# Expert stage of a vision block: three weight buffers filled from SyncE, rounding on ScalarE, spread threshold tests, 384-column second-layer products

## The chip, the cores and the metric

The kernel runs on one core of one Trainium2 chip. The metric is the device time of one execution in microseconds; lower is better.

## The reference

64 images become 197 tokens of 192 channels each (patch embedding, layer norm), pass causal attention with rotary turns, and then two sets of four experts. What the changed code computes is the last part:

```python
def _ffn(x, W1, b1, W2, b2):                 # 192 -> 768 -> 192
    return gelu(x @ W1 + b1) @ W2 + b2       # exact gelu
pc = softmax(h @ Wsc + bsc)                  # "common" experts, 4
route_c, pmax_c = argmax(pc), max(pc)
dropped = rank of the token in its expert by pmax_c >= N // 4
common = sum over e of (route_c == e) * _ffn(h, W1c[e], b1c[e], W2c[e], b2c[e])
unique = the same with Wsu, W1u, ... (4 "unique" experts)
out = h1 + common * scale_c + dropped * unique * scale_u
```

So each token goes through one common expert, and the tokens that overflow their expert's capacity of 3152 go through one unique expert too.

## The kernel before

The program has three stages. `attention` does all up to the layer norm before the experts and writes the tokens to DRAM, sorted by common expert. `common` runs the common experts over 53 tiles of 256 sorted tokens; in the same loop it finds which tokens overflow and makes a list of them. `unique` runs the unique experts over the listed tokens (19 tiles or so) and adds into the output.

All order is written by hand: each engine has its own instruction stream, an iteration `k` of `body(k)` per tile, and waits on semaphores. In `common`, iteration k does on TensorE (PE): `turn(k-1)` (four transposes into a PSUM bank), `layer1(k-2)` (30 products of 256 columns in three blocks), `layer2(k-3)` (36 products of 192 columns). Every float32 operand is split in a rounded part ("hi") and the rest ("lo"), and a product is hi*hi + hi*lo + lo*hi (`split3`, lines 174 to 176). ScalarE (ACT) does `x_hi` (rounds the transposed tile), `gelus` (six activations). VectorE (DVE) does `x_lo` (the rest of the tile), `parts` (for each of three blocks: round the activations, L1753, and subtract, L1755), `result` (L1766 to L1771: add bias, scale, add the residual). GpSimd (POOL) scatters the results to `out`. SyncE (SP) loads the tiles' rows, five buffers deep.

Weights of an expert (w1 of 1.57 MB, w2 of 1.18 MB) have two buffers, used by tiles of even and odd number. ACT issues their loads: `weights1(k-1)`, `weights2(k-1)` and `biases(k-1)` stand in ACT's stream around `x_hi` and `gelus`. A load is skipped by a condition (`cond=new`) where the buffer holds the expert already; the two values for each load are read from a table in SBUF into registers (L1675). `biases` waits for `ydone`, the end of `result(k-3)` in the same iteration.

Beside the tiles runs a search for the score threshold of each expert: 26 tests (`BISECT`), each one `count_above` on DVE (compare 100x512 scores, L1790; reduce, L1792), one product `count` on PE, and `narrow` on DVE. Four are done ahead of the loop (`EARLY`); then two in each of iterations 0 to 10. From `LATE` = 11 on `late(k - LATE)` does one step per iteration of working out the list; GpSimd then writes the list with 100 indirect scatters of 128 entries, `PLACES` = 4 per iteration (`place_rows`, L1571) from iteration 23.

`unique` has the same engine streams in a loop of run-time length, with its weight loads on ACT too.

Of the kernel before, what the change touches and what calls it, by code (L numbers as in the profile page):

```python
# [34 lines left out]
T = 100  # L35
# [35 lines left out]
FOLD_AT = LATE + 10  # L71
PLACE_FROM = FOLD_AT + 2
PLACES = 4
# [1346 lines left out]
def table_flags(dve, link, plan, n):  # L1420
# [12 lines left out]
    link(dve.tensor_tensor(flag[:, 2:TABLE], expert[:, 2:TABLE], expert[:, 0:TABLE - 2], ALU.not_equal))  # L1433
# [6 lines left out]
def common(nc, sb, sem, psum, identity, plan, sorted_rows, unique_list, w_parts, b1, b2, out):  # L1440
# [5 lines left out]
    with ExitStack() as own:  # L1446
# [12 lines left out]

        rows = [buf(f"rows{i}", [128, 2, ROW]) for i in range(DEEP)]  # L1460
        w1b, w2b = two("w1", [128, Q1, 2, WC], F32R), two("w2", [128, Q2, 2, WC], F32R)
        b1b, b2b = two("b1", [128, FT]), two("b2", [128, C])
# [6 lines left out]
        above, work = buf("above", [T, NT, EXPERTS]), buf("work", [T, NT, EXPERTS])  # L1469
        mask16 = buf("mask16", [T, NT, EXPERTS], BF16)  # L1470
# [6 lines left out]
        stepv = buf("stepv", [T, 1])  # L1477
# [9 lines left out]
        w1_loaded, w2_loaded, bias_loaded = (twos(n) for n in ("w1_loaded", "w2_loaded", "bias_loaded"))  # L1487
        turned, xhi, xlo, l1, gelu, ahi, alo, l2 = (
            sem(n) for n in ("turned", "xhi", "xlo", "l1", "gelu", "ahi", "alo", "l2"))
        ysummed, ydone = sem("ysummed"), sem("ydone")  # L1490
# [7 lines left out]
        l2_bank = [psum[:, 4 + i, 0:C] for i in range(2)]  # L1498
# [8 lines left out]
        def landed(eng, s, n, per):  # L1507

            if n >= 0:
                eng.wait_ge(s[n % 2], per * (n // 2 + 1))  # L1510
# [9 lines left out]
        with nc.Block() as block:  # L1520
            @block.sync
            def _(sp):
# [14 lines left out]

                def body(k):
                    load_rows(tile(k))
                    if k == 2:  # L1540
                        sp.wait_ge(empty_set, 2)
                        sp.dma_start(unique_list.rearrange("(p n) o -> p (n o)", p=128), empty[:]).then_inc(list_set, 16)
                        fold_rows(0, ids[:])
                    if k == FOLD_AT:
                        sp.wait_ge(pos_ready, 1)
                        fold_rows(1, pos_u[:])
                run(body)
                for i in range(2):
                    sp.wait_ge(w1_loaded[i], 16 * ((TILES_C + 1 - i) // 2))
                    sp.wait_ge(w2_loaded[i], 16 * ((TILES_C + 1 - i) // 2))  # L1550
                    sp.wait_ge(bias_loaded[i], 32 * ((TILES_C + 1 - i) // 2))

            @block.gpsimd
            def _(pool):
# [20 lines left out]
                def body(k):  # L1575
                    scatter(tile(k - 4))
                    for t in range(PLACES * (k - PLACE_FROM), PLACES * (k - PLACE_FROM + 1)):
                        if 0 <= t < SCATTERS:
# [10 lines left out]
            def _(pe):  # L1589
# [11 lines left out]
                def layer1(n, k):  # L1601
# [6 lines left out]
                    w, x_, low = w1b[n % 2], xt[n % 2], xt_lo[n % 2]  # L1608
# [11 lines left out]
                def layer2(n, k):  # L1620
# [7 lines left out]
                    for f in (2 * k, 2 * k + 1):  # L1628
                        q, at = divmod(f * C, WC)
                        w = [w2b[p][:, q, a, at:at + C] for a in range(2)]  # L1630
# [13 lines left out]

                def prefix(n):
# [6 lines left out]
                def body(k):  # L1652
                    turn(tile(k - 1))
                    layer1(tile(k - 2), 0)
                    if EARLY + 2 * k < BISECT:
                        count(EARLY + 2 * k)
                    if k == LATE + 1:
                        count(BISECT)
                    if k in (LATE + 2, LATE + 7):
                        prefix((k - LATE) // 5)  # L1660
# [12 lines left out]
            def _(act):  # L1673
                def entry(n, column, most):
                    return act.value_load(table[0:1, n + column * TABLE:n + column * TABLE + 1], min_val=0, max_val=most)  # L1675

                def weights1(n):

                    if n is None:
                        return  # L1680
                    e, new, p = entry(n, 1, ALL_E - 1), entry(n, 2, 1) > 0, n % 2
                    since(act, l1, 3 * n - 3)
                    act.dma_start(w1b[p][:].bitcast(F32).rearrange("p q a n -> p q (a n)"),
                                 w_parts[bass.ds(e * QE, Q1)].rearrange("q p n -> p q n"), cond=new)\
                        .then_inc(w1_loaded[p], 16)

                def weights2(n):

                    if n is None:
                        return  # L1690
                    e, new, p = entry(n, 1, ALL_E - 1), entry(n, 2, 1) > 0, n % 2
                    since(act, l2, n - 1)
                    act.dma_start(w2b[p][:].bitcast(F32).rearrange("p q a n -> p q (a n)"),
                                 w_parts[bass.ds(e * QE + Q1, Q2)].rearrange("q p n -> p q n"), cond=new)\
                        .then_inc(w2_loaded[p], 16)

                def biases(n):
                    if n is None:
                        return
                    e, new, p = entry(n, 1, ALL_E - 1), entry(n, 2, 1) > 0, n % 2  # L1700
                    since(act, ydone, n - 1)
                    act.dma_start(b1b[p][:], b1[bass.ds(e, 1)].rearrange("e p n -> (e p) n"), cond=new)\
                        .then_inc(bias_loaded[p], 16)
# [597 lines left out]
```

## Time and profile before

| | us |
|---|---|
| median of 3 runs (lowest, highest) | 2280.63 (2276.98, 2286.22) |
| the profiled execution | 2288.61 |
| its span, first to last instruction | 2286.9 |
| `attention` and clearing its semaphores | 0 to 1475 |
| `common`, iterations 0 to 10 (threshold tests) | 1475 to 1642.4 |
| `common`, iterations 11 to 18 (early steps of the list) | 1642.4 to 1712.9 |
| `common`, iterations 19 to 52 | 1712.9 to 2036.4 |
| `common`, last tiles | 2036.4 to 2060.3 |
| `unique` from its first transposes | 2086.5 to 2287 |

Over the span PE is busy 80%, DVE 67%, ACT 43% and POOL 53%. The busy shares are means over stages, so the table above, cut at the first transposes of an iteration, is what to go by. The mean granted PE clock is 0.90 of full speed.

### The profile page before, as it was taken

The numbers are of one execution on the slowest core, as the hardware profiler recorded it, in microseconds if no ns is written. First come the engines' busy times: TensorE is split into PE (matmuls) and PEld (weight loads), VectorE is DVE, ScalarE is ACT, GpSimd is POOL, SyncE is SP. The second block draws the span as 40 slices with busy tenths as digits, with TensorE's granted clock in tenths as the row PEclk, the third lists the DMA queues.
The fourth block names the chain that finished last, engine by engine and source line by source line (L and its number), as shares of the span: only waits on it lengthen the run. The fifth ranks groups of instructions, "written<-read, shape, count | busy, mean of one in ns | idle before, by whom it ended". The sixth has DMA issues, their size and how long they took to land. (4 is left out here: it accounts for less than half of the span.)

```text
span 2286.9 us, 54320 instructions
## 1 busy us (share of the span) xinstructions
PE 1828.2 (80%) x18557; PEld 1643.3 (72%) x18557; DVE 1532.7 (67%) x3836; ACT 977.1 (43%) x2042; POOL 1215.3 (53%) x1593
## 2 busy tenths in 40 slices
PE   2799989989889889889898885056799889893886
PEld 2688868777777777777777764055798878883876
DVE  3578877777777777777777764265678556662564
ACT  2356656656556556556555542011232223231222
POOL 3456656767757767666667634201123656622553
PEclk9799989989989989989999975568899999996998
DMA  2446555656656656666666543531122542414542
GB/s 89 116 140 177 167 150 174 202 166 198 206 153 201 202 159 202 188 181 189 183 189 203 157 120 104 175 108 39 47 72 79 169 161 73 166 54 161 129 106 49
DMA packets 175345, 331.82 MB, mean 145 GB/s; under 512 B 53105, under 2 KB 120666, under 8 KB 175092
## 3 DMA queue, kind: packets, MB, share of 16 engines
q1 hardware_dynamic: 132372, 247.84, 37.0%
q0 software_dynamic: 25696, 40.79, 6.6%
q10 hardware_dynamic: 17024, 39.96, 5.1%
q8 instruction: 143, 2.34, 0.4%
q14 instruction: 110, 0.90, 0.1%
HBM read 374.57 MB, written 124.64 MB: 218 GB/s over the span
## 5 line engine op out<-in xcount | busy, mean ns | idle before, releaser
L1077 DVE TENSOR_REDUCE s_row_max<-psum 100x4 f32<-100x800 f32 (+2 forms) x320 | 282.7, 900 | 71.5 <-PE psum L653 70.1
L1561 POOL DMA_INDIRECT out_rows<-s_c_y,s_c_idx_out x106 | 104.3, 984 | 355.6 <-DVE s_c_y L1771 335.5
L897 ACT ACTIVATE s_p_k<-psum 100x800 f32<-100x800 f32 (+2 forms) x320 | 240.7, 777 | 83.6 <-PE psum L681 83.6
L1323 POOL TENSOR_SCALAR_AFFINE_SELECT s_p_k<-s_p_k 100x400 f32<-100x400 f32 (+2 forms) x320 | 193.9, 616 | 141.7 <-ACT s_p_k L897 141.6
L174 PE MATMUL psum<-s_w_hi,s_n1t_hi 128*100 128x384 f32 (+1 forms) x512 | 170.0, 332 | 104.1 <-DVE s_n1t_lo L1041 93.3
L174 PE MATMUL psum<-s_wemb_hi,s_x_hi 128*100 128x192 f32 x768 | 209.9, 273 | 37.5 <-DVE s_x_lo L972 34.4
L1288 POOL TENSOR_TENSOR s_rstd<-s_var_eps,s_minus_half 100x2 f32<-100x2 f32 x192 | 135.5, 706 | 188.9 <-DVE s_var_eps L1022 187.8
L1712 ACT CAST s_c_xt<-psum 128x512 fp32r<-128x512 f32 x53 | 31.1, 586 | 414.1 <-issue 274.6
L175 PE MATMUL psum<-s_wemb_lo,s_x_hi 128*100 128x192 f32 x768 | 204.2, 266 | 0.0
L176 PE MATMUL psum<-s_wemb_hi,s_x_lo 128*100 128x192 f32 x768 | 203.7, 265 | 0.0
L174 PE MATMUL psum<-s_c_w,s_c_act_hi 128*128 128x192 f32 x636 | 178.6, 281 | 21.2 <-DVE s_c_y L1771 21.2
L174 PEld LDWEIGHTS psum<-s_w_hi,s_n1t_hi 128*100 128x100 f32 x512 | 89.4, 175 | 124.8 <-DVE s_n1t_lo L1041 102.7
L175 PE MATMUL psum<-s_c_w,s_c_act_hi 128*128 128x192 f32 x636 | 176.3, 277 | 0.0
L176 PE MATMUL psum<-s_c_w,s_c_act_lo 128*128 128x192 f32 x636 | 176.0, 277 | 0.0
L174 PEld LDWEIGHTS psum<-s_wemb_hi,s_x_hi 128*100 128x100 f32 x768 | 137.7, 179 | 45.3 <-issue 32.2
L1313 POOL TENSOR_TENSOR s_qk_rot<-s_roped 100x192 f32<-100x192 f32 x256 | 162.6, 663 | 10.2 <-DVE s_roped L1053 10.2
L175 PE MATMUL psum<-s_w_lo,s_n1t_hi 128*100 128x384 f32 (+1 forms) x512 | 159.4, 311 | 0.0
L1353 POOL DMA_INDIRECT sorted_rows<-s_stage,s_pos_common x128 | 132.0, 1031 | 51.3 <-issue 33.1
L176 PE MATMUL psum<-s_w_hi,s_n1t_lo 128*100 128x384 f32 (+1 forms) x512 | 159.1, 311 | 0.0
L1053 DVE TENSOR_TENSOR s_roped<-psum,s_turns 100x768 f32<-100x768 f32 x128 | 122.5, 957 | 42.9 <-PE psum L176 38.3
L1723 ACT ACTIVATE s_c_act<-psum,s_c_b 128x256 f32<-128x256 f32 x318 | 124.2, 487 | 63.1 <-PE psum L1617 49.5
L174 PEld LDWEIGHTS psum<-s_c_w,s_c_act_hi 128*128 128x128 f32 x636 | 124.0, 195 | 27.0 <-DVE s_c_y L1771 27.0
(259 smaller groups left out, 6316.3 us busy)
## 6 DMA issues: line engine op xcount, KB each, us to landing
s_c_w<-w_parts ACTq DMA_DIRECT2D x53, 1536.0 KB
s_c_w<-w_parts ACTq DMA_DIRECT2D x53, 1152.0 KB
s_x_in<-in_x SPq DMA_DIRECT2D x64, 600.0 KB, 7.9
s_u_w<-w_parts ACTq DMA_DIRECT2D x19, 1536.0 KB
s_q_stack<-qk_dram SPq DMA_DIRECT2D x384, 75.0 KB
s_k_stack<-qk_dram SPq DMA_DIRECT2D x384, 75.0 KB
s_c_rows<-sorted_rows SPq DMA_DIRECT2D x53, 452.0 KB, 3.4
expert_in<-s_packed SPq DMA_DIRECT2D x64, 353.1 KB
```

The costliest lines, as they stand in the source:

```text
L174: eng.matmul(out, a_hi, b_hi, start=first, stop=False)
L175: eng.matmul(out, a_hi, b_lo, start=False, stop=False)
L176: return eng.matmul(out, a_lo, b_hi, start=False, stop=last)
L897: ins = act.activation(dst.rearrange("p (s a) q -> p a s q", a=2), t_banks[:, :, at0:at0 + (b - a) * n].rearrange("p a (s q) -> p a s q", ...
L1053: dve.tensor_tensor(roped[t][:].rearrange("p a (x n) -> p a x n", n=CH), src.unsqueeze(1).to_broadcast([T, 2, parts, CH]), turns_sb[:, t]. ...
L1077: ins = dve.tensor_reduce(rmax[at.u % 2][:, t, 0:HEADS].rearrange("p (a s) -> p a s", a=2)[:, :, a:b], s_banks[:, :, at0:at0 + (b - a) * n ...
L1288: pool.tensor_tensor(rstd[n][:], var_eps[n][:], half[:], ALU.pow).then_inc(root_done[n], 1)
L1313: ins = pool.tensor_tensor(dst[:, :, a], r[:, 0, :, a], r[:, 1, :, 1 - a], ALU.add)
L1323: ins = pool.affine_select(out=d, in_=d, compare_op=ALU.is_ge, fill=0.0, base=0, pattern=[[0, 2 * (b - a)], [1, T]], channel_multiplier=-1)
L1353: pool.indirect_dma_start(sorted_rows, bass.IndirectOffsetOnAxis(ap=plan["pos_c"][:, g:g + 1], axis=0), stage[j % STAGES][:, t, :], None, ...
L1561: pool.indirect_dma_start(out, bass.IndirectOffsetOnAxis(ap=idx_out[n % 2][:, i:i + 1], axis=0), y[n % 2][:, i, :], None, bounds_check=NRO ...
L1723: ins = act.activation(act_f[n % 2][:, f, :], l1_bank[k][:, i, :], ACT.Gelu, bias=b1b[n % 2][:, f:f + 1])
```

## The change

In `common` the weights get three buffers (`SETS_C`), and SP issues their loads: `weights1(k)` and `weights2(k-1)` behind `load_rows(k)`. A buffer's wait is for the tile three back. With three buffers the table flags a load where the expert differs from that of three tiles back, so an expert is loaded three times and not twice. The rounding of the activations moves from DVE's `parts` to ACT's `gelus`. The second of the two tests in an iteration moves: one now stands at the head of PE's iteration, the other between the two layers. The compare of a test writes bfloat16 with the expert index outside (a write step of 128 elements) so that its reduce reads in order; `stepv` becomes a constant. `late` does two steps per iteration, `FOLD_AT` comes 4 iterations earlier, and the 100 placement scatters are spread evenly from iteration 19 to 53. In both `common` and `unique` the second layer multiplies by the hi and lo weights at once (384 columns into two halves of a PSUM bank) and adds lo*hi to the first half; `result` adds the halves.

```diff
+SETS_C = 3
-FOLD_AT = LATE + 10
-PLACES = 4
+FOLD_AT = LATE + 6
...
-    link(dve.tensor_tensor(flag[:, 2:TABLE], expert[:, 2:TABLE], expert[:, 0:TABLE - 2], ALU.not_equal))
+    lag = 2 if n else SETS_C
+    link(dve.tensor_tensor(flag[:, lag:TABLE], expert[:, lag:TABLE], expert[:, 0:TABLE - lag], ALU.not_equal))
...
@@ common, SP
+                def weights1(n):
...
+                    e, new, p = entry(n, 1, ALL_E - 1), entry(n, 2, 1) > 0, n % SETS_C
+                    since(sp, l1, 3 * (n - SETS_C + 1))
+                    sp.dma_start(w1b[p][:]...., cond=new).then_inc(w1_loaded[p], 16)
+                def weights2(n):
...
+                    since(sp, l2, n - SETS_C + 1)
+                    sp.dma_start(w2b[p][:]...., cond=new).then_inc(w2_loaded[p], 16)
+                    since(sp, ydone, n - SETS_C + 1)
+                    sp.dma_start(b1b[p][:], ...)
+                    for i in range(2):
+                        sp.dma_start(b2b[p][:, i, :], ...)
                 def body(k):
                     load_rows(tile(k))
+                    weights1(tile(k))
+                    weights2(tile(k - 1) if k > 2 else None)
+                    if k < 2:
+                        weights2(k)
@@ common, POOL
-                    for t in range(PLACES * (k - PLACE_FROM), PLACES * (k - PLACE_FROM + 1)):
+                    for t in range(SCATTERS):
+                        if PLACE_FROM + t * (TILES_C + 1 - PLACE_FROM) // SCATTERS == k:
@@ common, PE (layer2; the same in unique)
-                            mm = split3(pe, l2_bank[i], act_p[0][p][:, f, s], act_p[1][p][:, f, s], w[0], w[1],
-                                        f == 0, f == FT - 1)
+                            pe.matmul(l2_bank[i], act_p[0][p][:, f, s], w, start=(f == 0), stop=False, ...)
+                            mm = pe.matmul(l2_bank[i][:, 0, :], act_p[1][p][:, f, s], w[:, 0, :], start=False,
+                                           stop=(f == FT - 1), ...)
@@ common, PE, body
                     turn(tile(k - 1))
-                    layer1(tile(k - 2), 0)
-                    if EARLY + 2 * k < BISECT:
-                        count(EARLY + 2 * k)
+                    test(k, 1)                       # count(EARLY + 2 * k - 1)
...
+                    layer1(tile(k - 2), 0)
                     layer1(tile(k - 2), 1)
                     layer1(tile(k - 2), 2)
+                    test(k, 0)                       # count(EARLY + 2 * k)
                     layer2(tile(k - 3), 0)
                     layer2(tile(k - 3), 1)
-                    if EARLY + 2 * k + 1 < BISECT:
-                        count(EARLY + 2 * k + 1)
                     layer2(tile(k - 3), 2)
@@ common, ACT (weights1, weights2, biases are gone)
                         ins.then_inc(gelu, 1)
+                        if k == 0:
+                            since(act, l2, n - 1)
+                        act.wait_ge(gelu, 3 * n + k + 1)
+                        act.copy(act_p[0][n % 2][:, f, :], act_f[n % 2][:, f, :]).then_inc(ahi, 1)
@@ common, DVE
-                    dve.tensor_copy(act_p[0][p][:, f, :], act_f[p][:, f, :]).then_inc(ahi, 1)
...
-                    for i in range(2):
-                        ins = dve.tensor_tensor(ysum[:, i, :], l2_bank[i], b2b[p][:], ALU.add)
+                    dve.tensor_tensor(ysum[:], l2_banks[:, :, 1, :], b2b[n % SETS_C][:], ALU.add).then_inc(b2_added, 1)
+                    dve.wait_ge(b2_added, n + 1)
+                    ins = dve.tensor_tensor(ysum[:], l2_banks[:, :, 0, :], ysum[:], ALU.add)
...
-                    link(dve.tensor_tensor(above[:], keys[:], per_expert(cand), ALU.is_ge))
+                    link(dve.tensor_tensor(found[:].rearrange("p e t -> p t e"), keys[:], per_expert(cand), ALU.is_ge))
...
                 def body(k):
+                    test(k, 1, narrow)
                     x_lo(tile(k - 1))
-                    count_above(EARLY + 2 * k)
+                    test(k, 0, count_above)
+                    late(2 * (k - LATE))
                     parts(tile(k - 2), 0)
-                    narrow(EARLY + 2 * k)
                     parts(tile(k - 2), 1)
-                    count_above(EARLY + 2 * k + 1)
                     parts(tile(k - 2), 2)
+                    test(k, 0, narrow)
+                    late(2 * (k - LATE) + 1)
                     result(tile(k - 3))
-                    narrow(EARLY + 2 * k + 1)
-                    late(k - LATE)
+                    test(k + 1, 1, count_above)
@@ unique, DVE
+                    dve.tensor_tensor(ysum[:], l2_banks[:, :, 0, :], ysum[:], ALU.add).then_inc(ysummed, 1)
+                    since(dve, ysummed, tile, 2, 2)
```

ACT's stream in `common`, one iteration before the change (w1, w2, b1, b2 are the weight and bias buffers, the last digit the buffer's number):

```order
L1712 CAST s_c_xt0<-psum 128x512
L1723 ACTIVATE s_c_act1<-psum,s_c_b11 128x256 x6
L1675 TENSOR_LOAD s_tables
L1675 ISA x2
...
L1693 DMA s_c_w20<-w_parts 128x3x768
...
L1702 DMA s_c_b10<-in_b1 128x6
L1704 ISA
L1704 DMA s_c_b20<-in_b2 128x192
...
L1683 DMA s_c_w11<-w_parts 128x4x768
L1712 CAST s_c_xt1<-psum 128x512
```

The same iteration of ACT after the change:

```order
L1724 CAST s_c_xt1<-psum 128x512
L1735 ACTIVATE s_c_act0<-psum,s_c_b12 128x256 x2
L1742 CAST s_c_act_hi0<-s_c_act0 128x512
...
L1742 CAST s_c_act_hi0<-s_c_act0 128x512
L1724 CAST s_c_xt0<-psum 128x512
```

Between two `x_hi` all table reads and DMAs are gone, and three rounding copies have come. Those DMAs stand now in SP's stream, one iteration of which reads:

```order
L1534 DMA s_c_rows0<-sorted_rows 128x904
L1545 TENSOR_LOAD s_tables
...
L1553 DMA s_c_w12<-w_parts 128x4x768
...
L1563 DMA s_c_w21<-w_parts 128x3x768
L1567 ISA
L1567 DMA s_c_b11<-in_b1 128x6
L1570 ISA
L1570 DMA s_c_b21<-in_b2 128x192 x2
L1533 TENSOR_LOAD s_tables
```

Before the change SP's iteration was the first of these DMAs and its table read alone; rows and weights now share SP's queue.

DVE's stream in a test iteration before the change, from one `result` on (cand, thr, gain are the test's small operands):

```order
L1766 TENSOR_TENSOR s_c_ysum<-psum,s_c_b20 128x192 x2
L1768 CAST s_c_idx_out0<-s_c_rows0 128x2
L1771 SCALAR_TENSOR_TENSOR s_c_y0<-s_c_ysum,s_c_rows0 128x192 x2
L1799 TENSOR_SCALAR s_c_gain<-psum,s_c_stepv 100x4
L1802 TENSOR_TENSOR s_c_thr<-s_c_thr,s_c_gain 100x4
L1803 TENSOR_SCALAR s_c_stepv<-s_c_stepv 100x1
L1804 TENSOR_SCALAR s_c_cand<-s_c_thr,s_c_stepv 100x4
L1742 TENSOR_TENSOR s_c_xt_lo1<-psum,s_c_xt1 128x256
L1743 TENSOR_TENSOR s_c_xt1<-psum,s_c_xt1 64x256
L1790 TENSOR_TENSOR s_c_above<-s_keys,s_c_cand 100x512
L1792 TENSOR_REDUCE s_c_cnt16<-s_c_above 100x4
L1753 CAST s_c_act_hi0<-s_c_act0 128x512
```

And after it:

```order
L1777 TENSOR_TENSOR s_c_ysum<-psum,s_c_b21 128x384
L1779 TENSOR_TENSOR s_c_ysum<-psum,s_c_ysum 128x384
L1781 CAST s_c_idx_out1<-s_c_rows1 128x2
L1784 SCALAR_TENSOR_TENSOR s_c_y1<-s_c_ysum,s_c_rows1 128x192 x2
L1803 TENSOR_TENSOR s_c_found<-s_keys,s_c_cand 100x128x4
L1805 TENSOR_REDUCE s_c_cnt16<-s_c_found 100x4
L1813 TENSOR_SCALAR s_c_gain<-psum 100x4
L1815 TENSOR_TENSOR s_c_thr<-s_c_thr,s_c_gain 100x4
L1816 TENSOR_SCALAR s_c_cand<-s_c_thr 100x4
L1756 TENSOR_TENSOR s_c_xt_lo0<-psum,s_c_xt0 128x256
L1757 TENSOR_TENSOR s_c_xt0<-psum,s_c_xt0 64x256
L1803 TENSOR_TENSOR s_c_found<-s_keys,s_c_cand 100x128x4
```

A whole test (compare and reduce) now stands directly behind `result`, ahead of the next iteration's `x_lo`.

## Rows read from the trace of the kernel before

**Rows 1.** Busy time by stretch: us; PE, PEld, DVE, ACT, POOL busy; PEclk, DMA, GB/s.
```profile
1475.00:1642.40 167.40, 96.35 (x625) 93.21 (x626) 107.99 (x264) 29.08 (x65) 14.23 (x16) 0.75 0.24 78
1642.40:1712.90 70.50, 66.86 (x567) 65.87 (x566) 51.71 (x122) 21.47 (x54) 16.40 (x16) 0.98 0.22 70
1712.90:2036.40 323.50, 287.21 (x2383) 280.18 (x2383) 210.01 (x488) 95.31 (x239) 164.82 (x168) 0.97 0.38 124
2036.40:2060.30 23.90, 20.46 (x174) 19.71 (x172) 14.29 (x36) 6.06 (x16) 5.88 (x6) 1.00 0.04 13
...
2086.50:2287.00 200.50, 153.36 (x1228) 148.67 (x1228) 103.52 (x286) 51.83 (x127) 93.99 (x69) 0.89 0.44 117
```

**Rows 2.** Timeline, one threshold-test iteration: start us, us, instruction, [idle before it <- releaser].
```profile
1576.84 0.60 PE L1597 MATMUL psum<-s_identity,s_c_rows 128*128 128x128 f32 x4
...
1581.65 0.42 DVE L1742 TENSOR_TENSOR s_c_xt_lo<-psum,s_c_xt 128x256 fp32r<-128x256 f32 x1 [2.55 <-ACT s_c_xt L1712]
...
1584.38 0.24 PE L1643 MATMUL psum<-s_c_cnt,s_ones 100*100 100x4 bf16 x1 [5.76 <-DVE s_c_cnt L1792]
...
1593.75 0.49 PE L1597 MATMUL psum<-s_identity,s_c_rows 128*128 128x128 f32 x3
```

**Rows 3.** Timeline, start of the common stage: two tests with nothing beside them.
```profile
1478.14 0.69 DVE L1790 TENSOR_TENSOR s_c_above<-s_keys,s_c_cand 100x512 f32<-100x512 f32 x1
...
1481.04 0.69 DVE L1790 TENSOR_TENSOR s_c_above<-s_keys,s_c_cand 100x512 f32<-100x512 f32 x1
```

**Rows 4.** VectorE groups by shape, common stage: count | busy, mean ns | idle.
```profile
L1755 DVE TENSOR_TENSOR s_c_act_lo<-s_c_act,s_c_act_hi 128x512 fp32r<-128x512 f32 x159 | 112.8, 709 | 5.5
L1753 DVE CAST s_c_act_hi<-s_c_act 128x512 fp32r<-128x512 f32 x159 | 76.7, 483 | 27.1 <-ACT s_c_act L1723 26.0
...
L1792 DVE TENSOR_REDUCE s_c_cnt<-s_c_above 100x4 bf16<-100x512 f32 x26 | 27.4, 1055 | 0.9
...
L1840 DVE TENSOR_REDUCE s_c_left<-s_c_work 100x128 f32<-100x512 f32 x1 | 0.7, 689 | 0.0
```

**Rows 5.** TensorE timeline, first layer of tile 25 after its weight wait: ends.
```profile
1789.94 0.55 PE L1612 MATMUL psum<-s_c_xt,s_c_w 128*128 128x256 f32 x1 [4.41 <-issue]
...
1795.20 0.33 PE L1617 MATMUL psum<-s_c_xt,s_c_w 128*128 128x256 f32 x1
```

**Rows 6.** TensorE timeline, one tile without waits: transposes, second layer, next transposes.
```profile
1680.31 0.60 PE L1597 MATMUL psum<-s_identity,s_c_rows 128*128 128x128 f32 x4
...
1684.16 0.25 PE L174 MATMUL psum<-s_c_w,s_c_act_hi 128*128 128x192 f32 x1
...
1688.16 0.60 PE L1597 MATMUL psum<-s_identity,s_c_rows 128*128 128x128 f32 x4
```

**Rows 7.** TensorE timeline, attention stage: two of the 384-column products, ten apart.
```profile
706.63 0.34 PE L175 MATMUL psum<-s_w_lo,s_n1t_hi 128*100 128x384 f32 x1
...
708.38 0.34 PE L176 MATMUL psum<-s_w_hi,s_n1t_lo 128*100 128x384 f32 x1
```

**Rows 8.** Timeline, one iteration with placement scatters on GpSimd.
```profile
1770.48 0.75 DVE L1771 SCALAR_TENSOR_TENSOR s_c_y<-s_c_ysum,s_c_rows 128x192 f32<-128x192 f32 x2
...
1773.62 0.58 ACT L1712 CAST s_c_xt<-psum 128x512 fp32r<-128x512 f32 x1 [6.58 <-issue]
...
1774.10 2.30 ACT L1723 ACTIVATE s_c_act<-psum,s_c_b 128x256 f32<-128x256 f32 x6
...
1779.83 0.75 DVE L1771 SCALAR_TENSOR_TENSOR s_c_y<-s_c_ysum,s_c_rows 128x192 f32<-128x192 f32 x2
```

**Rows 9.** Waits, 1642 to 2060: us in total, times, longest.
```profile
ACT s_c_xt L1712 <- issue: 215.8, 34, 7.5
```

**Rows 10.** DMA queues, 1783.8 to 1792.8: packets, MB, share of 16 engines.
```profile
q10 hardware_dynamic: 931, 2.75, 87.7%
```

**Rows 11.** Chain that ended last, unique stage, two successive results: start us, us.
```profile
2166.50 0.63 DVE s_u_ysum L2195 x2
...
2175.31 0.63 DVE s_u_ysum L2195 x2
```

More of the change, by code:

```diff
@@ L1458, in two, with some @@
             return [buf(f"{name}{i}", shape, dt) for i in range(2)]
+        def some(name, shape, dt=F32):
+            return [buf(f"{name}{i}", shape, dt) for i in range(SETS_C)]
         rows = [buf(f"rows{i}", [128, 2, ROW]) for i in range(DEEP)]
-        w1b, w2b = two("w1", [128, Q1, 2, WC], F32R), two("w2", [128, Q2, 2, WC], F32R)
-        b1b, b2b = two("b1", [128, FT]), two("b2", [128, C])
+        w1b, w2b = some("w1", [128, Q1, 2, WC], F32R), some("w2", [128, Q2, 2, WC], F32R)
+        b1b, b2b = some("b1", [128, FT]), some("b2", [128, 2, C])
         xt, xt_lo = two("xt", [128, 2, TS], F32R), two("xt_lo", [128, TS], F32R)
@@ L1486, in common @@
         rows_in = [sem(f"rows_in{i}") for i in range(DEEP)]
-        w1_loaded, w2_loaded, bias_loaded = (twos(n) for n in ("w1_loaded", "w2_loaded", "bias_loaded"))
+        w1_loaded, w2_loaded, bias_loaded = ([sem(f"{n}{i}") for i in range(SETS_C)]
+                                             for n in ("w1_loaded", "w2_loaded", "bias_loaded"))
         turned, xhi, xlo, l1, gelu, ahi, alo, l2 = (
             sem(n) for n in ("turned", "xhi", "xlo", "l1", "gelu", "ahi", "alo", "l2"))
-        ysummed, ydone = sem("ysummed"), sem("ydone")
+        ysummed, ydone, b2_added = sem("ysummed"), sem("ydone"), sem("b2_added")
         counted, summed, gained = sem("counted"), sem("summed"), sem("gained")
@@ L1497, in common @@
         l1_bank = [psum[:, 1 + k, :].rearrange("p (f t) -> p f t", f=2) for k in range(3)]
-        l2_bank = [psum[:, 4 + i, 0:C] for i in range(2)]
+        l2_banks = psum[:, 4:6, 0:2 * C].rearrange("p n (a c) -> p n a c", a=2)
+        l2_bank = [l2_banks[:, i] for i in range(2)]
         bank_pre, bank_tot = psum[0:T, 6, :], psum[0:T, 7, :]
@@ L1509, in landed @@
             if n >= 0:
-                eng.wait_ge(s[n % 2], per * (n // 2 + 1))
+                eng.wait_ge(s[n % len(s)], per * (n // len(s) + 1))
         def run(body):
@@ L1547, in _ @@
                 run(body)
-                for i in range(2):
-                    sp.wait_ge(w1_loaded[i], 16 * ((TILES_C + 1 - i) // 2))
-                    sp.wait_ge(w2_loaded[i], 16 * ((TILES_C + 1 - i) // 2))
-                    sp.wait_ge(bias_loaded[i], 32 * ((TILES_C + 1 - i) // 2))
+                for i in range(SETS_C):
+                    loads = (TILES_C + SETS_C - 1 - i) // SETS_C
+                    sp.wait_ge(w1_loaded[i], 16 * loads)
+                    sp.wait_ge(w2_loaded[i], 16 * loads)
+                    sp.wait_ge(bias_loaded[i], 48 * loads)
             @block.gpsimd
@@ L1607, in layer1 @@
                     since(pe, gelu, 3 * n + k - 2)
-                    w, x_, low = w1b[n % 2], xt[n % 2], xt_lo[n % 2]
+                    w, x_, low = w1b[n % SETS_C], xt[n % 2], xt_lo[n % 2]
                     for i in range(2):
@@ L1643, in count, with test @@
                     pe.matmul(bank_cnt, ones16[:], cnt16[:], start=True, stop=True).then_inc(summed, 1)
+                def test(k, half):
+                    i = EARLY + 2 * k - half
+                    if EARLY <= i < BISECT:
+                        count(i)
                 def prefix(n):
@@ L1673, in _ @@
             def _(act):
[L1674 to L1703, printed above, removed]
-                    act.dma_start(b2b[p][:], b2[bass.ds(e, 1)].rearrange("e p n -> (e p) n"), cond=new)\
-                        .then_inc(bias_loaded[p], 16)
                 def x_hi(n):
@@ L1798, in narrow @@
                     dve.wait_ge(summed, i + 1)
-                    dve.tensor_scalar(gain[:], bank_cnt, float(CAPACITY), stepv[:, 0:1], ALU.is_ge, ALU.mult)\
-                        .then_inc(gained, 1)
+                    step = 2.0 ** -(i + 1)
+                    dve.tensor_scalar(gain[:], bank_cnt, float(CAPACITY), step, ALU.is_ge, ALU.mult).then_inc(gained, 1)
                     dve.wait_ge(gained, i + 1)
-                    dve.tensor_tensor(thr[:], thr[:], gain[:], ALU.add)
-                    link(dve.tensor_scalar(stepv[:], stepv[:], 0.5, None, ALU.mult))
-                    link(dve.tensor_scalar(cand[:], thr[:], stepv[:, 0:1], None, ALU.add))
+                    link(dve.tensor_tensor(thr[:], thr[:], gain[:], ALU.add))
+                    link(dve.tensor_scalar(cand[:], thr[:], step / 2, None, ALU.add))
                 def scan(n):
@@ L1931, in unique @@
         l1_bank = [psum[:, 1 + k, :].rearrange("p (f t) -> p f t", f=2) for k in range(3)]
-        l2_bank = [psum[:, 4 + i, 0:C] for i in range(2)]
+        l2_banks = psum[:, 4:6, 0:2 * C].rearrange("p n (a c) -> p n a c", a=2)
+        l2_bank = [l2_banks[:, i] for i in range(2)]
         def since(eng, s, tile, per, add):
```

82 lines of the change are left out of this document (51 added, 31 removed).

## The prediction

> **What bounds the kernel now.** I read the busy time by stretch first, then the timeline of one iteration of each kind, then the waits behind each engine's first instruction, and last the DMA queues at a change of expert. The reader is to see in the first [rows 1] that three stretches differ. While the threshold tests run (167.4 us) PE is busy for 96 us at a granted clock of 0.75, so it is not the bound. In iterations 11 to 18 (70.5 us) PE is busy 95%. In iterations 19 to 52 (323.5 us, 9.5 us an iteration) PE is busy 89% and DVE 65%. In `unique` PE is busy 76%.
>
> A tile in which nothing waits takes 7.85 us from transposes to transposes: 3.85 to the second layer and 4.00 for it [rows 6]. The later iterations take 9.35 [rows 8] because they close a loop through three engines. `result` ends at 1771.23; ACT's `x_hi` starts at 1773.62, 2.4 us later, its wait of 6.58 put down to issue; the gelus follow, then DVE's three pairs of round and subtract, then the next `result`, which ends 9.35 after the first. What lies in the 2.4 us is ACT's table reads and DMA issues behind `biases`, which waits for `ydone`. The waits show the same all along: 34 times, 215.8 us in total, ACT stood in front of `x_hi` on issue [rows 9]. Most of this is time in which ACT has nothing to do anyway; only the last 2.4 us of an iteration are on the path.
>
> A test iteration takes 16.91 us [rows 2]. PE stands 5.76 us for the first count, since DVE's `x_lo` is ahead of the compare and itself stood 2.55 us for ACT.
>
> **The change, steady tile.** ACT no longer issues anything, so the 2.4 us go and the loop opens. `x_hi` depends on the transposes alone. PE should then be the bound. Its tile changes in `layer2` only: 36 products of 192 columns in 4.00 us (0.111 each) [rows 6] become 12 of 384 and 12 of 192. Ten products of 384 columns took 1.75 us in `attention` [rows 7], 0.175 each. 12 × 0.175 + 12 × 0.111 = 3.43, so a tile takes 7.85 to 7.98 less 0.57: 7.3 to 7.4, and I take 7.42 with some slack for gaps. Do the others stay below?
> - ACT: `x_hi` 0.58, six activations 2.30 [rows 8], and three copies of 128x512. The nearest rows are ACT's own cast at 0.58 [rows 8] and DVE's cast at 0.483 [rows 4]; with 0.6 each ACT takes 4.7.
> - DVE: it loses three casts (1.45) and keeps three subtracts of 0.709 [rows 4], `x_lo` 2 × 0.42 [rows 2] and the 0.75 of the last step [rows 8]. The bias was added in two pieces of 192 columns, 0.63 together [rows 11]. Now there are two additions of 384 columns, each about that, so `result` grows by 0.57 to 0.7 and is 2.1. Sum 5.1.
> - POOL: 168 scatters in 34 iterations took 164.8 [rows 1], 4.9 an iteration. Spread evenly it stays under 7.4.
> - The chain: the next `layer2` starts 3.85 after the transposes, and `result` ends 2.1 after the last product. So 1.7 us are left, and `x_lo` fits behind it.
>
> 34 iterations × 7.42 = 252.
>
> **Change of expert.** After the wait for new weights PE started the first layer at 1789.94, 4.41 late, and took 5.3 us over it instead of 3.4 [rows 5]; second-layer weights come later still. Three changes of expert lie in the 323.5. In this window the queue moved 2.75 MB in 9.0 us and was busy 87.7% [rows 10], about 310 GB/s. An expert's weights are these 2.75 MB, so one copy needs 9 us and three need 27. With three buffers the first is issued two iterations and more ahead (some 18 us), the second and third an iteration apart. Each then has its 9 us inside an iteration or two, and rows of 0.46 MB share the queue. I leave 6 us for the three changes together: 258 in place of 323.5, **−65**. Bounds: 252 and 282.
>
> **Tests.** With nothing beside it a test takes 2.90 us, 0.69 for the compare [rows 3] and 1.055 for the reduce, which reads with a stride; a reduce of as many elements in order took 0.689 [rows 4]. That saves 0.37 each. The new compare writes with a stride. No row shows such a write; its price lies between 0.69 (as now) and 1.06 (what the strided read costs), and I take 0.69, since DVE handles the same 512 elements. The Trainium skill says otherwise ("SBUF — State Buffer", Specifications): lines are of 16 bytes, and full bandwidth wants at least two hits per line, which a write step of 256 bytes never gives. By it the compare would pay what the reduce saves, and the sum would be about 5 us higher.
>
> In the new iteration the second test's compare stands directly behind `result`, and its count at the head of PE's next iteration. The path from the last product is 0.3 to `result`, 2.0 for it, compare 0.69, reduce 0.69, 0.4 to the end of the count: 4.1. Then the first layer, 3.4 at the full clock and 5.3 at the low one [rows 5]; I take 5.0, since PE will still stand for a third of the time. Then the other test's count, whose compare is long done, 0.2, and the second layer 3.4: 12.7 in place of 16.9. The last stretch at either clock makes it 11.2 to 14. Eight full iterations (3 to 10) give 8 × 4.2 = 34, the four early tests and the first three iterations 3 more: **−37** (bounds −23 and −48), so iteration 11 begins at 1605.
>
> **Iterations 11 to 18.** `late` does two steps per iteration here, so DVE gets work that lay beyond 1712.9. What that is I take from DVE's 210.0 us there [rows 1]: 34 × (0.84 + 3 × 1.19 + 1.38) = 197, so 13 us. 24 casts leave (−11.6), eight larger results come (+5). So DVE has 58 us instead of 52, in runs of up to 4 us per iteration that stand ahead of `parts` and `result` and cannot always be hidden. I put half of the 6 on the path, and nothing of PE's 0.57 gained: 74 for 70.5, **+3** (bounds −9, where PE gains and all hides, and +10). If a late step delays `x_lo` or `result`, PE's `layer2` is late next.
>
> **Tail.** The last tiles (23.9 us) [rows 1] lose two or three second layers' 0.57, and the loop's wait: −4.
>
> **`unique`.** Here ACT still issues. Two results lie 8.81 apart [rows 11], PE is not the bound, so the shorter second layer buys nothing on the loop and the longer `result` costs 0.6. Some 10 of its 19 tiles are bound so: **+6** (bounds −9, if the second layer does lie on the path, and +11). The other edits (constant `stepv`, buffers' counts on SP) are a few tenths of a us in engines that wait.
>
> Sum: −65 − 37 + 3 − 4 + 6 = −97. The profiled execution took 2288.6, 8 above the median of the runs; 2280.6 − 97 = **2184**. A measurement here tells about 0.5%, 11 us, from no change.
>
> **Rivals.**
> 1. The tile stays at 8.0: products of 384 columns into two halves of a bank cost more than in `attention`, or a gap opens at the 1.7 us of slack. For it: [rows 7] show such products with another operand pair. Against it: the same count of streamed columns. 34 × 0.57 = 19: 2203.
> 2. The changes of expert cost 10 us each as before. For it: three copies in place of two, 8.25 MB in three iterations of 7.4, 22 us, where 310 GB/s [rows 10] move 6.9 MB; rows queue behind them in SP's one queue, and SP's stream waits ahead of `load_rows`. Against it: rows are five buffers deep and the issue is two iterations earlier. +24: 2208. The Trainium skill has a rule on this side ("DMA: Bandwidth & Descriptors", Issuing engines are not separate DMA queues): all DMAs run on the same 16 engines whoever issues them, and only sequencer time is saved. No row here shows two issuers against one.
> 3. Better: the clock rises in the tests (11.2 us an iteration, −12), and iterations 11 to 18 hide their steps (−12): 2160.
> 4. Other sign: the rounding copies make ACT the bound of every tile in `common`. ACT's iteration is 2.9 plus three copies. It takes PE's place at 1.5 us a copy; the gain of 97 over 42 tiles is 2.3 each, so it decides at (7.4 + 2.3 − 2.9) / 3 = 2.3. At 2.6 the tile is 10.7, and the time 2184 + 42 × 3.3 = 2320. Against it: 0.58 for a cast of that shape on ACT [rows 8].
>
> **How the numbers follow.** The main case, 2165 to 2205 by the bounds above, gets 0.57; rival 1 0.19; rival 2 0.12; rival 3 0.07; rival 4 0.03; a change that does nothing 0.02. I predict 2184. The range takes the main case, rivals 1 and 2 with some of their spread, and leaves out rival 4 and the lower end of 3: 2160 to 2222. Faster by over 0.5% means below 2269; all but rival 4 and the last give that: 0.95, same 0.02, slower 0.03.
>
> **What would show it.** In the profile after: transposes 7.3 to 7.5 apart in iterations 19 to 52; no wait of `x_hi` on issue; 24 products of `layer2` in 3.4 us; iteration 11 at 1605; test iterations near 12.7, with PE's one long stand at its head; waits for weights under 3 us in all three changes; `unique` 6 us longer. ACT's copies over 1 us, tiles of 8 us, or PE standing 5 us at tiles 25, 32 and 41 would make the prediction wrong.

## The result, and the profile after

The changed kernel takes 2228.8 us (median of 4 runs, 2226.85 to 2232.0) against 2280.1 before: a ratio of 0.977, 95% interval 0.975 to 0.980. It is faster, by 51 us where the prediction said 96, and 7 us above the top of its range, 2222. Times and ratios in this document are of runs in the fast state; one run of e10, which took 3370.9 us, is left out.

The profiled execution spans 2226.8 us, 60 less than the one before; 13 of these 60 lie in `attention`, which the change does not touch (`common` begins at 1462 instead of 1475; in the profiles of all runs below, with the same `attention`, it begins between 1457 and 1472). The busy time by stretch, cut as in [rows 1] at the first transposes of iterations 11, 19 and 53 and of `unique`:

```profile
1462.00:1618.20 156.20, 87.99 (x528) 84.67 (x529) 129.87 (x207) 45.42 (x92) 20.42 (x16) 0.74 0.30 104
1618.20:1695.30 77.10, 67.26 (x473) 66.31 (x472) 64.19 (x149) 38.43 (x80) 17.59 (x16) 0.91 0.21 65
1695.30:1970.70 275.40, 261.96 (x1975) 260.13 (x1974) 161.01 (x340) 161.29 (x340) 163.12 (x165) 0.97 0.54 179
1970.70:2019.70 49.00, 19.89 (x138) 19.42 (x136) 12.51 (x28) 8.93 (x19) 16.81 (x18) 0.71 0.15 48
2019.70:2226.80 207.10, 143.37 (x1024) 137.38 (x1024) 113.67 (x303) 51.74 (x127) 94.31 (x68) 0.88 0.43 113
```

| stretch | before | after | change | predicted |
|---|---|---|---|---|
| tests, to iteration 11 | 167.4 | 156.2 | −11 | −37 |
| iterations 11 to 18 | 70.5 | 77.1 | +7 | +3 |
| iterations 19 to 52 | 323.5 | 275.4 | −48 | −65 |
| to the first transposes of `unique` | 50.1 | 49.0 | −1 | −4 |
| `unique` | 200.5 | 207.1 | +7 | +6 |

So 47 us come from the changed stages, and two terms hold most of the miss: 26 us in the tests, 17 in iterations 19 to 52. DVE in the first row is busy 130 us, 22 more than before, although it lost the casts.

**Tests.** DVE's groups by shape in `common` (count, then busy us and mean ns, then idle) answer to [rows 4]:

```profile
L1803 DVE TENSOR_TENSOR s_c_found<-s_keys,s_c_cand 100x512 bf16<-100x512 f32 x26 | 63.7, 2450 | 0.6
L1805 DVE TENSOR_REDUCE s_c_cnt<-s_c_found 100x4 bf16<-100x512 bf16 x26 | 17.8, 686 | 0.9
```

The reduce fell from 1055 to 686 ns as forecast. The compare, 690 ns before, takes 2450. The timeline of a test iteration, the place of [rows 2]:

```profile
1531.94 0.60 PE L1637 MATMUL psum<-s_identity,s_c_rows 128*128 128x128 f32 x4
...
1532.20 0.56 DVE L1777 TENSOR_TENSOR s_c_ysum<-psum,s_c_b 128x384 f32<-128x384 f32 x1 [0.59 <-PE psum L1675]
...
1534.05 2.43 DVE L1803 TENSOR_TENSOR s_c_found<-s_keys,s_c_cand 100x512 bf16<-100x512 f32 x1
...
1537.25 0.21 PE L1685 MATMUL psum<-s_c_cnt,s_ones 100*100 100x4 bf16 x1 [4.71 <-DVE s_c_cnt L1805]
...
1546.05 0.60 PE L1637 MATMUL psum<-s_identity,s_c_rows 128*128 128x128 f32 x4
```

The order is the forecast one: `result`, a test right behind it, PE's one long stand at its head. The path to the count is longer by the compare, and this iteration takes 14.1 us; iterations 3 to 10 take 14.0 to 16.7, where 12.7 was predicted.

**Iterations 19 to 52.** PE's timeline of a plain tile, the place of [rows 6] (transposes, first product of the second layer, next transposes), and then the waits in this stretch (us in total, times, longest):

```profile
1710.20 0.60 PE L1637 MATMUL psum<-s_identity,s_c_rows 128*128 128x128 f32 x4
...
1714.23 0.34 PE L1673 MATMUL psum<-s_c_w,s_c_act_hi 128*128 128x384 f32 x1
...
1717.66 0.60 PE L1637 MATMUL psum<-s_identity,s_c_rows 128*128 128x128 f32 x4
```

```profile
ACT s_c_act L1735 <- DMA s_c_b<-in_b: 33.8, 5, 9.1
...
PE psum L1637 <- DMA s_c_rows<-sorted_rows: 10.2, 3, 3.9
...
SPq L1533 <- DMA out_rows<-s_c_y,s_c_idx_out: 75.5, 31, 5.5
```

The tile is 7.46 us, the second layer 3.43, and no `x_hi` waits on issue any more [rows 9]. But 34 × 7.46 = 254, and the stretch took 275: the three changes of expert cost 22 us together, some 7 each, not 6 together. PE no longer waits for weights there. Its transposes wait for *rows*, ACT's activations for biases. SP itself stands 75.5 us in front of the load of rows, until the scatter that frees a row buffer has landed. Around the first change, the scatters issued by POOL, the row loads issued by SP, and PE's transposes:

```profile
1736.79 0.97 POOL L1601 DMA_INDIRECT out_rows<-s_c_y,s_c_idx_out  x1 [0.30 <-issue]
...
1744.26 0.97 POOL L1601 DMA_INDIRECT out_rows<-s_c_y,s_c_idx_out  x1 [0.30 <-issue]
```

```profile
1739.87 0.34 SPq L1534 DMA_DIRECT2D s_c_rows<-sorted_rows  x1
...
1750.69 0.35 SPq L1534 DMA_DIRECT2D s_c_rows<-sorted_rows  x1
```

```profile
1747.50 0.60 PE L1637 MATMUL psum<-s_identity,s_c_rows 128*128 128x128 f32 x4
...
1754.96 0.60 PE L1637 MATMUL psum<-s_identity,s_c_rows 128*128 128x128 f32 x4
...
1765.01 0.65 PE L1637 MATMUL psum<-s_identity,s_c_rows 128*128 128x128 f32 x4 [2.43 <-DMA s_c_rows<-sorted_rows]
```

From the end of the scatter's issue to the next row load pass 2.1 us the first time (1737.76 to 1739.87) and 5.5 the second (1745.23 to 1750.69), when weights are moving. Rows, weights and biases of that iteration then all leave late. The load at 1739.87 is that of tile 25 (counted back from the last load), whose transposes start at 1747.50: it left 7.6 us ahead of them, as in the plain tiles. The load at 1750.69, of tile 26, left 4.3 us ahead; the rows of the next tile, loaded at 1758.15, come too late.

**Iterations 11 to 18.** All of the +7 lies in iteration 11, which takes 15.1 us (8.0 before): the last of the 26 tests stands at its head. The other seven take 62.0 us, 62.5 before.

### The profile page after: what moved, and what is told of

Read it like the earlier page. It is cut to its first block and busy times, and to the rows that moved or that the text cites. A ratio compares the mean times of both kernels' runs of the same rounds, so it can differ in the third digit from the quotient of the medians.

```text
span 2226.8 us, 52496 instructions
## 1 busy us (share of the span) xinstructions
PE 1782.0 (80%) x17717; PEld 1600.5 (72%) x17717; DVE 1524.3 (68%) x3667; ACT 1079.7 (48%) x2201; POOL 1225.7 (55%) x1593
## 5 line engine op out<-in xcount | busy, mean ns | idle before, releaser
L1077 DVE TENSOR_REDUCE s_row_max<-psum 100x4 f32<-100x800 f32 (+2 forms) x320 | 282.7, 900 | 70.5 <-PE psum L653 68.8
L1601 POOL DMA_INDIRECT out_rows<-s_c_y,s_c_idx_out x106 | 112.2, 1058 | 292.9 <-DVE s_c_y L1784 269.6
L1735 ACT ACTIVATE s_c_act<-psum,s_c_b 128x256 f32<-128x256 f32 x318 | 132.8, 468 | 133.5 <-PE psum L1657 94.3
L1673 PE MATMUL psum<-s_c_w,s_c_act_hi 128*128 128x384 f32 x636 | 190.0, 366 | 8.2 <-DVE s_c_y L1784 8.2
L1767 DVE TENSOR_TENSOR s_c_act_lo<-s_c_act,s_c_act_hi 128x512 fp32r<-128x512 f32 x159 | 109.0, 692 | 114.2 <-ACT s_c_act_hi L1742 111.8
L1675 PE MATMUL psum<-s_c_w,s_c_act_lo 128*128 128x192 f32 x636 | 160.9, 253 | 0.0
L828 ACT ACTIVATE s_xn<-s_xs,s_shift,s_rstd 100x192 f32<-100x192 f32 x128 | 63.1, 540 | 154.1 <-POOL s_shift L1290 154.1
L175 PEld LDWEIGHTS psum<-s_wemb_lo,s_x_hi 128*100 128x100 f32 x768 | 137.2, 179 | 0.0
```

Of the source, the lines that this page charges most:

```text
L175: eng.matmul(out, a_hi, b_lo, start=False, stop=False)
L1077: ins = dve.tensor_reduce(rmax[at.u % 2][:, t, 0:HEADS].rearrange("p (a s) -> p a s", a=2)[:, :, a:b], s_banks[:, :, at0:at0 + (b - a) * n ...
L1673: pe.matmul(l2_bank[i], act_p[0][p][:, f, s], w, start=(f == 0), stop=False, skip_group_check=True)
L1675: mm = pe.matmul(l2_bank[i][:, 0, :], act_p[1][p][:, f, s], w[:, 0, :], start=False, stop=(f == FT - 1), skip_group_check=True)
L1735: ins = act.activation(act_f[n % 2][:, f, :], l1_bank[k][:, i, :], ACT.Gelu, bias=b1b[n % SETS_C][:, f:f + 1])
```

## The experiments

Ratios are to the kernel before, run beside it on the same chip; the changed kernel has 0.977. The kernel before had medians of 2275 to 2280 us beside the different runs, so ratios compare better than times. Each run is the changed kernel with the edit shown.

### The compare of a test

```diff
 e1  above[T, NT, EXPERTS] float32, written in order; reduce reads with a step
 e2  found[T, NT, EXPERTS] bfloat16, written in order; reduce reads with a step
-    found = buf("found", [T, EXPERTS, NT], BF16)
+e3  found = buf("found", [T, EXPERTS, NT])            # float32, step kept
+e16 found = buf("found", [T, NT, EXPERTS, 2], BF16)   # written to every second place
```

e1: 

> The changed kernel with the compare of a test written in order in float32 and the reduce reading with a stride, as before the change. Theory (the strided write is what the tests lost): compare 0.69 us and reduce 1.05 in place of 2.43 and 0.69, 1.4 us less for each test on the path; four early tests and some eleven iterations make 21 us, so about 2207 us (2202 to 2213), early tests 2.7 apart, test iterations 13.0 to 13.4. Rival (PE at its low clock holds the test iterations, the compare is beside it): 2222 to 2229, iterations still 14 and more.

e2: 

> As the first, but the compare writes bfloat16 in order and the reduce reads bfloat16 with a stride of four elements. Theory (the large write step costs, not the type): compare 0.69 or so, reduce up to 1.05, time as the first run's, 2207. Rival (a two-byte write from four-byte operands is slow whatever its step): compare still 2.4, reduce 1.05, 2232.

e3: 

> The changed kernel with only the type of the compare's result set to float32, the step of 128 elements kept (512 bytes). Theory (large step): compare 2.4 us as in the changed kernel, 2229. Rival (two-byte writes of scattered elements): compare 0.7 to 1.1, 2202 to 2210.

e16: 

> The changed kernel with the compare writing bfloat16 into every second place (a step of four bytes, expert inside), the reduce reading it with a stride. First theory (any two-byte write that is not dense is slow): compare 2.4 us, 2228 to 2233. Second theory (two bytes and a large step together are slow): compare 0.7 to 1.05, reduce 0.7 to 1.05, 2203 to 2212.

| | compare, ns | reduce, ns | us | ratio (95%) |
|---|---|---|---|---|
| changed: bfloat16, step 256 bytes | 2450 | 686 | 2228.8 | 0.977 (0.975 to 0.980) |
| e1: float32 in order | 690 | 1061 | 2205.5 | 0.966 (0.963 to 0.969) |
| e2: bfloat16 in order | 690 | 686 | 2203.9 | 0.965 (0.961 to 0.968) |
| e3: float32, step 512 bytes | 1048 | 686 | 2203.9 | 0.968 (0.964 to 0.971) |
| e16: bfloat16, step 4 bytes | 730 | 1070 | 2210.2 | 0.971 (0.967 to 0.975) |

The groups of e3 and of e16 carry the verdict:

```profile
L1803 DVE TENSOR_TENSOR s_c_found<-s_keys,s_c_cand 100x512 f32<-100x512 f32 x26 | 27.2, 1048 | 0.6
```

```profile
L1803 DVE TENSOR_TENSOR s_c_found<-s_keys,s_c_cand 100x512 bf16<-100x512 f32 x26 | 19.0, 730 | 0.6
```

My first theory, that the large step alone costs 2.4 us, fell with e3; that two-byte writes with any gap are slow fell with e16. It takes two bytes *and* a large step. From which step on is open: no run writes two bytes with a step between 4 and 256 bytes, and e3 changes the step in bytes (512) with the type. Why it costs so much is open too. The expectation for e2 was wrong in a way that helps: its reduce, in bfloat16 with steps of 8 bytes, is as fast as one in order. In e2's profile iteration 11 begins 127 us after the first compare: −40 where −37 was predicted.

That stretch, from the first compare to iteration 11, also follows PE's granted clock, the first number behind POOL's in the rows below. These are e1, e2 and e3, in that order:

```profile
1464.10:1602.80 138.70, 91.70 (x528) 88.57 (x529) 96.21 (x209) 46.23 (x92) 14.28 (x16) 0.71 0.34 117
```

```profile
1472.20:1599.80 127.60, 87.21 (x528) 84.08 (x529) 87.03 (x209) 45.72 (x92) 14.24 (x16) 0.76 0.37 127
```

```profile
1462.50:1588.60 126.10, 79.85 (x527) 76.72 (x528) 95.51 (x209) 45.12 (x92) 14.23 (x16) 0.83 0.37 129
```

e1 and e3 spend nearly the same on a test (1.75 and 1.73 us), and their profiles differ by 12.6 us: from iteration 4 on e1's take 13.65, above the 13.0 to 13.4 expected, and e3's 11.2 to 12.7. So one profile tells this stretch to some 10 us; with e2's compare it took 127.6 us in e2, 129.4 in e13 and 132.0 in e14, against 156.2 in the changed kernel.

### The changes of expert

```diff
+e5  biases(n) issued between load_rows and weights1 on SP
+e6  load_rows(tile(k)) at the head of ACT's body(k), not on SP
+e7  new = entry(n, 2, 1) > (0 if n < SETS_C else 1)      # no reload after the third tile
+e8  e5 and e6
-    DEEP = 5
+e9  DEEP = 7
+e10 e9 and e5
```

e5: 

> The changed kernel with the bias loads of a tile issued ahead of the weight loads on SyncE. Theory (at a change of expert the small loads wait in SyncE's one queue behind 2.75 MB of weights: the biases, for which ScalarE's activations stood 33.8 us in five waits, and the rows, for which the transposes stood 10.2 us in three): activations no longer wait for biases, the rows still wait; iterations 19 to 52 fall from 275 to about 269 us, 2223. Rival (the transfers themselves, three copies at some 390 GB/s, hold it; order in the queue does not matter): 273 to 278, 2226 to 2231.

e6: 

> The changed kernel with the rows of the tiles issued by ScalarE, in a queue of their own, the weights and biases from SyncE. Theory (one queue): no wait of the transposes for rows, 10 us and some of the low clock behind it are gone, iterations 19 to 52 at 260 to 268 us, 2215 to 2222. Rival (transfers hold it): as the changed kernel, 273 to 278. Second rival (a table read and an issue in ScalarE's stream close its loop again): 7.46 per plain tile rises to 8 or more.

e7: 

> The changed kernel with the loads of the second to fourth expert left out (tiles after the third reload nothing, so most tiles use the first expert's weights): what all changes of expert cost together. Both theories: iterations 19 to 52 at 34 x 7.46 = 254 us, 22 less than the changed kernel's 275, so 2207. If much of the 22 us remains, the waits there are not of the loads.

e8: 

> The two edits together: rows from ScalarE, biases ahead of the weights. Theory (one queue): at each change only the weights themselves can be late; iterations 19 to 52 at 254 to 261 us, 2208 to 2215. Rival (transfers hold it): 270 to 278 us.

e9: 

> The changed kernel with seven buffers for the rows of a tile instead of five, all queues as changed. Theory, second form (the load of a tile's rows waits for the scatter of the tile five back to land, 75.5 us in 31 waits of SyncE; at a change of expert that scatter lands late because it shares the DMA engines with the weights, and SyncE then issues rows, weights and biases late): rows are issued several us earlier, the transposes' 10 us of waiting go, the activations still wait for biases; iterations 19 to 52 at 260 to 268 us instead of 275, 2214 to 2222. Rival (three copies fill the transfers): 272 to 278, 2226 to 2231.

e10: 

> Seven row buffers, and the biases ahead of the weights. Theory, second form: neither rows nor biases are late, iterations 19 to 52 at 254 to 260 us, 2208 to 2214. Rival (transfers): 268 to 278, 2222 and more.

"Ahead" is how long before its transposes the load of a plain tile's rows leaves.

| | iterations 19 to 52, us | ahead, us | transposes wait for rows, us | us | ratio (95%) |
|---|---|---|---|---|---|
| changed | 275.4 | 7.6 | 10.2 | 2228.8 | 0.977 (0.975 to 0.980) |
| e5 | 274.6 | 7.6 | 12.5 | 2230.2 | 0.976 (0.973 to 0.979) |
| e6 | 271.8 | 7.7 | 11.1 | 2226.9 | 0.976 (0.973 to 0.979) |
| e7 | 253.6 | 7.6 | none | 2210.4 | 0.969 (0.964 to 0.973) |
| e8 | 271.4 | 7.7 | 12.3 | 2228.5 | 0.977 (0.975 to 0.979) |
| e9 | 254.9 | 11.1 | none | 2205.9 | 0.970 (0.966 to 0.974) |
| e10 | 268.3 | 7.9 | 9.7 | 2214.2 | 0.972 (0.968 to 0.976) |

e7 shows the size: without reloads every iteration takes 7.46. The first theory, that small loads stand behind weights in one queue, fell: with the biases first (e5) the activations no longer wait for them, and the time is the same, because the rows come as late as before; and rows in a queue of their own (e6, e8) are late too. e6's second rival fell as well: with one table read and one issue in ACT's stream plain tiles stay at 7.46. With two more row buffers, and the loads of weights all there, the stretch is 254.9, within 1.3 us of having no reload, and better than the 260 to 268 expected. SP's waits in e9 in that stretch, the stretch itself, and the load and the transposes of tile 26:

```profile
SPq L1567 <- DVE s_c_y L1784: 47.1, 33, 2.9
SPq L1563 <- PE psum L1675: 13.7, 20, 1.4
```

```profile
1691.40:1946.30 254.90, 253.96 (x1974) 253.64 (x1973) 161.12 (x340) 161.40 (x340) 162.96 (x165) 1.00 0.56 191
```

```profile
1739.95 0.35 SPq L1534 DMA_DIRECT2D s_c_rows<-sorted_rows  x1
...
1751.08 0.60 PE L1637 MATMUL psum<-s_identity,s_c_rows 128*128 128x128 f32 x4
```

The wait for the scatter is gone; DMA is as busy as in the changed kernel (0.56, 0.54) and PE stands 0.9 us in all. So the DMA engines had room for three copies. The wait as such is not the cost: in e7, where no weights move, SP waits for scatters longer than in the changed kernel (98.2 us in 34 waits), and no transposes stand. What the runs have in common is how far ahead the rows leave: with 7.6 to 7.9 us the changes of expert cost 15 to 22 us, with 11.1 they cost 1. This explains e10, whose time lies where its rival put it: the biases wait for a `result`, and put ahead of the weights they make SP stand (32.8 us in 28 waits, 5.3 for scatters) before it issues the weights and then the next rows, so these leave only 7.9 us ahead. Not tested apart are whether the scatter lands later because the weights use the same DMA engines, how much of a row load's delay is its late issue and how much its transfer beside the weights, and what the third copy adds to it (no run has two weight buffers filled from SP).

### What opened the loop, and the other parts

```diff
 e11  the copy to act_hi back in DVE's parts, none on ACT
 e12  common: split3 (36 products of 192 columns), result with one addition
 e15  weights1(k), weights2(k-1) and the biases at the head of ACT's body(k); three buffers
 e4   unique: split3 and result as before
```

e11: 

> The changed kernel with the rounding of the activations back on VectorE (one part undone). Theory (what opened the loop is that ScalarE issues nothing; VectorE with 5.1 + 1.45 = 6.6 us stays under the tile): plain tiles stay at 7.46 to 7.6, iterations 11 to 18 get up to 8 us longer, 2229 to 2238. Rival (the copies were what held the tile): plain tiles of 8 us and more, 2250 and above.

e12: 

> The changed kernel with the second layer of the common stage in 36 products of 192 columns and the result in one addition, as before (one part undone; unique as changed). Theory (TensorE is the bound of a plain tile): plain tiles 7.95 to 8.0, 34 x 0.52 = 18 us in iterations 19 to 52 and 3 more before, 2246 to 2252. Rival (the longer additions cost what the products save): 2227 to 2235.

e15: 

> The changed kernel with the loads of weights and biases issued by ScalarE ahead of x_hi, three buffers kept. Theory of the prediction (table reads and issues in ScalarE's stream close the loop): plain tiles 8.5 to 9.4 us, iterations 19 to 52 at 300 us or more, 2255 and above. Rival (the third buffer, by which the wait is for a result an iteration older, opens the loop whoever issues): plain tiles 7.46 to 7.8, 2220 to 2238.

e4: 

> The changed kernel with the second layer and result of the unique stage as before the change (36 products of 192 columns, one addition of two pieces), the common stage as changed. Theory (there the loop through VectorE and ScalarE holds, and the longer result stands in it): the unique stage is 6 to 7 us shorter, 200 to 201 us from its first transposes to the end, 2222. Rival (the shorter second layer helps at least as much as the result costs): 2229 to 2233.

| | plain tile, us | iterations 11 to 18, 19 to 52, us | us | ratio (95%) |
|---|---|---|---|---|
| changed | 7.46 | 77.1, 275.4 | 2228.8 | 0.977 (0.975 to 0.980) |
| e11 | 7.46 | 81.5, 274.1 | 2226.0 | 0.977 (0.973 to 0.981) |
| e12 | 8.03 | 72.5, 286.5 | 2236.5 | 0.982 (0.979 to 0.986) |
| e15 | 8.48 | 82.0, 301.8 | 2265.3 | 0.995 (0.993 to 0.997) |
| e4 | | `unique`: 198.0 instead of 207.1 | 2219.1 | 0.973 (0.970 to 0.976) |

e15 confirms that loads of weights and biases in ACT's stream hold the tile, third buffer or not. It does not separate their issue from the wait for `result` in front of the biases; e6's one issue did not hold it. ACT's waits in e15, iterations 19 to 52:

```profile
ACT s_c_xt L1720 <- DVE s_c_y L1784: 66.0, 18, 3.7
ACT s_c_xt L1720 <- issue: 51.1, 11, 6.1
```

The rounding copies on ACT (e11) buy nothing on plain tiles and 4 us in iterations 11 to 18, which the whole time does not show. The wide products (e12) are worth 0.57 a tile as predicted, but only 8 us in all (12 by the ratios), less than the 17 to 23 expected. Iterations 11 to 18 take 4.6 us longer with them: PE's second layer stands 3.0 us there for a `result` (0.3 in e12) and the granted clock is 0.91 (0.98). And with tiles of 8.03 the changes of expert cost 13.5 us (286.5 − 34 × 8.03) instead of 22; the rows leave 8.8 us ahead there.

In `unique` the wide products and their longer `result` cost 5 to 10 us: the stage takes 203.2 to 207.1 us in all profiles that have them, 197.9 and 196.7 in e4 and e14. Two successive results of the changed kernel, the place of [rows 11]:

```profile
2100.60 0.63 DVE s_u_ysum L2215 x2
...
2110.01 0.63 DVE s_u_ysum L2215 x2
```

They lie 9.41 apart instead of 8.81, the 0.6 that was predicted.

### All together

e13 is e2's compare and e9's buffers; e14 adds e4's `unique`.

e13: 

> The changed kernel with the compare writing bfloat16 in order and with seven row buffers. Theory (the two misses are separate stretches and add up): 2228.8 less 22 to 26 for the tests and 20 for the changes of expert, 2180 to 2188. Rival (they overlap, or transfers and clock take part of it back): 2195 to 2205.

e14: 

> The same, with the second layer and the result of the unique stage as before the change. Theory: 6 to 8 us less than the run beside it, 2174 to 2182. Rival: the same as that run.

e13: 2183.3 us, 0.961 (0.958 to 0.964). e14: 2176.5 us, 0.957 (0.954 to 0.959), the best version found, 52 us below the changed kernel (46 by the ratios). The two misses add up: in e13's profile the stretch to iteration 11 takes 129.4 us and iterations 19 to 52 take 257.7. With both mended the kernel comes to what was predicted for the change, 2184, a ratio of 0.958, of which e13's 0.961 is within its interval.

## Why the prediction was wrong

- **The step that failed first: the price of the compare's stepped write,** "between 0.69 (as now) and 1.06 (what the strided read costs), and I take 0.69". It was 2.45, above the upper bound. The bound came from a read of float32, and was right for a write of float32 with a step of 512 bytes (1.05, e3); it did not hold for two bytes with a step of 256. With the 0.69 that the sum had assumed, the stretch falls by 35 to 40 us (e2, e13, e14), where 37 was predicted and 11 came. So this price is the whole miss of that term, within what one profile tells.
- The rule weighed there (the Trainium skill, "SBUF — State Buffer", Specifications: lines of 16 bytes, two hits per line for full bandwidth) had the right sign, and I should not have set it aside. It agrees with the reduces (steps of 8 bytes 686 ns, of 16 bytes 1061 and 1070) and with e3. What two bytes add it does not say.
- **The second: "rows are five buffers deep",** used against rival 2, and "I leave 6 us for the three changes together". It was 22. Rival 2 was nearer, with 30, and of its reasons the last one, that SP's stream waits ahead of `load_rows`, is what the runs bear out; the three copies cost 1 us once the rows left earlier (e9), and a queue of their own for the rows and biases ahead of the weights gave back 1 to 4 us (e5, e6, e8). [rows 10] counted the weights' transfer time and not who waits for whom: the load of tile 25 waited for the scatter of tile 20, whose issue ran from 1735.52 to 1737.76, so five buffers let rows leave 7.6 us ahead of their transposes, and at a change of expert that is too little.
- Iterations 11 to 18: +7 instead of +3, within the bounds but by another cause. The last of the 26 tests falls in iteration 11, which alone is 7 us longer; I had all of them before it. The steps of `late`, from which I had taken the +3, fall in the other seven iterations, and these are 0.5 us shorter.
- Right: the loop through ACT's issues and PE as the next bound (tile 7.46, predicted 7.42; e15); the second layer's 3.43; DVE and ACT under the tile; in `unique` +7 against +6, by the mechanism predicted (0.6 more between two results).
- The base: the profiled run before was 8 us above its median, and its `attention` 13 us longer than in the run after; this is most of why 60 us in the profiles are 51 in the medians.

## What to carry to other kernels

Price an operation by a row of the same access *and* the same element size; where none is there, the range must be wider than the nearest row. A prefetch is as deep as its oldest wait: count, in iterations, when the buffer that a load goes to comes free, and what the event that frees it shares with the load. The wait of the transposes for rows stood in no row of the kernel before: ask of every bound that you remove what it may have covered.

## What the runs showed of the hardware

- A DVE compare of 100x512 float32 takes 690 ns into dense float32 or bfloat16, 730 into bfloat16 with a step of 4 bytes, 1048 into float32 with a step of 512, and 2450 into bfloat16 with a step of 256.
- A sum over 512 elements takes 686 ns in order or in bfloat16 with steps of 8 bytes, and 1061 to 1070 with steps of 16 bytes, in float32 and bfloat16 alike.
- At the first change of expert, while weights moved, the next row load left 5.5 us after the scatter's issue ended, and 2.1 us one iteration earlier.
- In the changed kernel the first layer behind a wait of 2.4 us for rows took 5.05 us at a mean granted clock of 0.70 (1765.0 to 1770.6, a mix of the levels 1.2 and 2.4 GHz); in a plain tile it took 3.56. In e9, where PE stands 0.9 us in all, the granted clock of iterations 19 to 52 is 1.00 instead of 0.97.
